# First window attention: the last four heads' scores split over both row halves, and values from 192-column products

### Which function is being tuned?

```python
def sparse_attn(y):                      # WIN = 64, NH = 12, dh = 16, D = 192
    nW = N // WIN
    qkv = (y @ qkv_w + qkv_b).reshape(B, nW, WIN, 3, NH, dh)
    q, k, v = (qkv[:, :, :, 0], qkv[:, :, :, 1], qkv[:, :, :, 2])
    scores = jnp.einsum('bwqhd,bwkhd->bwhqk', q, k) * dh ** (-0.5)
    a = jax.nn.softmax(scores, axis=-1)
    o = jnp.einsum('bwhqk,bwkhd->bwqhd', a, v).reshape(B, N, D)
    return o @ proj_w + proj_b
...
x = ff(x)
x = sparse_attn(x)
x = x + identity
```

### What does the change do?

Heads 8 to 11 are split: the last query and key product is drained into both row halves (four ScalarE operations for two), and two of these heads are spread in each half. A pair has then, in each row half, a product of 256 columns for four heads and one of 128 columns for two heads, and the results lie in another order, which `SLOTS` undoes. GpSimd spreads the last keys with 2 operations over 128 rows instead of 4 over 64. VectorE does the same for the first tile. The value products have 192 columns instead of 256.

```diff
--- before.py
+++ after.py
@@ -49,7 +49,9 @@
 NH, DH = 12, 16
 HM = DM // DH
 HK = DT // DH
-KB = 2 * HK
+KT = HK // 2
+KB = HK + KT
+SLOTS = (4, 0, 1, 2, 3, 5)
 GP, GPAD = 49, 64
 NE, MI = 16, 512
 SI = 1024
@@ -275,7 +277,7 @@
         assert work.at <= CONSTS - 4 * FF - KEYS
 
         kraw, heads_out = YT[:, 0, 0:TT], bias_pe
-        kraw_tail = YT[DT:P, 1, 0:TT]
+        kraw_tail = YT[:, 1, 0:TT]
 
         merged = Region(4 * TOK, 4 * TOK + PK * D + 2 * FF)
         wvg = merged.rounded("value_group_split", 4 * GROUP_COLS, s=4)
@@ -370,7 +372,7 @@
         tokidx = work(2).bitcast(I32)
         qbias = work(1)
         kmask_half = work(HK)
-        kbias2 = work(NH - HM)
+        kmask_tail = work(NH - HM)
         qbias2 = work(1)
 
         def c(name):
@@ -821,8 +823,8 @@
                 for r in range(2):
                     a = P * (2 * g + r)
                     for n, (w, x) in enumerate(PARTS):
-                        mm = pe.matmul(PS[:, item.bank, 2 * P * r:2 * P * r + 2 * P], ys[:, b, x, a:a + P],
-                                       win_part(w, 2 * D, 2 * P), start=n == 0, stop=n == 4)
+                        mm = pe.matmul(PS[:, item.bank, 2 * P * r:2 * P * r + D], ys[:, b, x, a:a + P],
+                                       win_part(w, 2 * D, D), start=n == 0, stop=n == 4)
                 mm.then_inc(w_fill.sem, 1)
 
             def win_scores(i, b, p):
@@ -833,13 +835,15 @@
                     pe.wait_ge(w_kb.sem, w_kb.done(2 * i + b))
                 pe.wait_ge(w_sub.sem, w_sub.done(pair - 1))
                 pe.sem_inc(met_pe, 1)
-                for rows, part, at in ((slice(0, DT), 0, 0), (slice(DT, P), 0, 0), (slice(DT, P), 1, HK)):
-                    bank, lo = (0, HK * WIN) if rows.start == 0 else (1, at * WIN)
-                    for r in range(2):
-                        img = 2 * p + r
-                        q = slice(WIN * img, WIN * img + WIN)
-                        o = PS[WIN * r:WIN * r + WIN, bank, lo:lo + HK * WIN].rearrange("p (h n) -> p h n", n=WIN)
-                        mm = pe.matmul(o, qT[b][rows, part, q], kbd[b][rows, img, at:at + HK, :], start=True, stop=True)
+                for part, at, heads, places in ((0, 0, HK, (HK, 0)), (1, HK, KT, (KT, HK))):
+                    for bank, rows in enumerate((slice(0, DT), slice(DT, P))):
+                        lo = places[bank] * WIN
+                        for r in range(2):
+                            img = 2 * p + r
+                            q = slice(WIN * img, WIN * img + WIN)
+                            o = PS[WIN * r:WIN * r + WIN, bank, lo:lo + heads * WIN].rearrange("p (h n) -> p h n", n=WIN)
+                            mm = pe.matmul(o, qT[b][rows, part, q], kbd[b][rows, img, at:at + heads, :],
+                                           start=True, stop=True)
                 mm.then_inc(w_s.sem, 1)
 
             def win_turn(i, b, p):
@@ -858,10 +862,10 @@
                 if p == 0:
                     for g in range(2):
                         pe.wait_ge(*win_item(i, b, WV + g).drained())
-                for hp in range(NH // 2):
+                for slot, hp in enumerate(SLOTS):
                     for r in range(2):
                         mm = pe.matmul(PS[WIN * r:WIN * r + WIN, 4, VW * hp:VW * hp + VW],
-                                       ETb[:, p % 2, P * hp + WIN * r:P * hp + WIN * r + WIN],
+                                       ETb[:, p % 2, P * slot + WIN * r:P * slot + WIN * r + WIN],
                                        vbd[:, b, 2 * p + r, hp, :], start=True, stop=True)
                 mm.then_inc(w_pv.sem, 1)
 
@@ -1348,9 +1352,12 @@
 
                 item = win_item(i, b, WQK)
                 act.wait_ge(*item.filled())
-                act.activation(kraw_tail, PS[DT:P, item.bank, :], ACT.Identity, bias=bcols[DT:P, _B["qk"]][:, 2:3])
-                act.activation(qT[b][DT:P, 1, :], PS[0:DT, item.bank, :], ACT.Identity,
-                               bias=qbias2[0:DT, 0:1], scale=float(DH) ** -0.5).then_inc(item.drain.sem, 1)
+                for rows in (slice(0, DT), slice(DT, P)):
+                    act.activation(kraw_tail[rows], PS[DT:P, item.bank, :], ACT.Identity, bias=bcols[DT:P, _B["qk"]][:, 2:3])
+                for rows in (slice(0, DT), slice(DT, P)):
+                    ins = act.activation(qT[b][rows, 1, :], PS[0:DT, item.bank, :], ACT.Identity,
+                                         bias=qbias2[0:DT, 0:1], scale=float(DH) ** -0.5)
+                ins.then_inc(item.drain.sem, 1)
 
             def win_q_main(i, b):
                 item = win_item(i, b, WQ)
@@ -1603,7 +1610,7 @@
             qk = bcols[:, _B["qk"]]
             dve.tensor_scalar(qbias, qk[:, 0:1], float(DH) ** -0.5, None, ALU.mult).then_inc(consts_ready, 1)
             dve.tensor_tensor(kmask_half, kmask[:, 0:HK], kmask[:, HK:HM], ALU.add).then_inc(consts_ready, 1)
-            dve.tensor_copy(kbias2, kmask[:, HK:HM]).then_inc(consts_ready, 1)
+            dve.tensor_tensor(kmask_tail[:, 0:KT], kmask[:, 0:KT], kmask[:, HM - KT:HM], ALU.add).then_inc(consts_ready, 1)
             dve.tensor_scalar(qbias2, qk[:, 2:3], float(DH) ** -0.5, None, ALU.mult).then_inc(consts_ready, 1)
 
 
@@ -1719,9 +1726,9 @@
             def win_spread_tails():
 
                 dve.wait_ge(*win_item(0, 0, WQK).drained())
-                for h in range(HK):
-                    ins = dve.tensor_scalar(kbd[0][DT:P, :, HK + h, :], kraw_tail.rearrange("p (i n) -> p i n", i=IPT),
-                                            kmask[DT:P, HK + h:HK + h + 1], None, ALU.mult)
+                for h in range(KT):
+                    ins = dve.tensor_scalar(kbd[0][:, :, HK + h, :], kraw_tail.rearrange("p (i n) -> p i n", i=IPT),
+                                            kmask_tail[:, h:h + 1], None, ALU.mult)
                 ins.then_inc(w_kb.sem, 1)
 
             ff_banks(ffs[0], False, weights_split)
@@ -1744,7 +1751,7 @@
                 return x.rearrange("p (h n) -> p h n", h=NH)
 
             def win_shift(pair, p):
-                s = heads(PS[:, 0:2, :].rearrange("p b n -> p (b n)")[:, HK * WIN:HK * WIN + NH * WIN])
+                s = heads(PS[:, 0:2, :].rearrange("p b n -> p (b n)")[:, KT * WIN:KT * WIN + NH * WIN])
                 dve.wait_ge(w_s.sem, w_s.done(pair))
                 dve.tensor_reduce(mx12[:, p % 2, :], s, AX, ALU.max).then_inc(w_mx.sem, 1)
                 dve.wait_ge(w_mx.sem, w_mx.done(pair))
@@ -2218,9 +2225,9 @@
                 pool.sem_inc(met_pool, 1)
                 pool.wait_ge(*win_item(i, b, WQK).drained())
                 pool.sem_inc(met_pool, 1)
-                for h in range(HK):
-                    ins = pool.tensor_scalar(kbd[b][DT:P, :, HK + h, :], kraw_tail.rearrange("p (i n) -> p i n", i=IPT),
-                                             kmask[DT:P, HK + h:HK + h + 1], None, ALU.mult)
+                for h in range(KT):
+                    ins = pool.tensor_scalar(kbd[b][:, :, HK + h, :], kraw_tail.rearrange("p (i n) -> p i n", i=IPT),
+                                             kmask_tail[:, h:h + 1], None, ALU.mult)
                 ins.then_inc(w_kb.sem, 1)
                 pool.wait_ge(w_kb.sem, w_kb.done(2 * i + b))
                 pool.sem_inc(met_pool, 1)
```

### What did one profiled run look like?

How to read it: one execution, slowest core, us unless ns; L and a number is a source line. 1 busy time by engine, 2 the same in 40 slices (tenths; PEclk the granted TensorE clock), 3 DMA queues, 4 the chain that set the end, 5 groups by cost and what they waited for, 6 DMA issues and landing times.

```text
span 1258.8 us, 23717 instructions
## 1 busy us (share of the span) xinstructions
PE 1187.1 (94%) x7590; PEld 963.8 (77%) x7590; DVE 753.6 (60%) x1658; ACT 606.3 (48%) x994; POOL 554.9 (44%) x414
## 2 busy tenths in 40 slices
PE   8999999899999999999799999999999999999980
PEld 7988886666667888888788888887777777777760
DVE  3775655666674655777455222234777777777755
ACT  0135554555555555454443222224666666666643
POOL 1454362878672444221033775000565555554540
PEclk9989999999999999999899999999999999999995
DMA  7690000000003000000000754414333333333326
GB/s 269 237 294 1 1 1 1 2 1 1 1 1 93 1 1 1 2 2 1 1 5 9 253 182 156 134 30 169 63 53 52 52 52 53 53 54 52 52 27 203
DMA packets 68788, 82.16 MB, mean 65 GB/s; under 512 B 17089, under 2 KB 62945, under 8 KB 65633
## 3 DMA queue, kind: packets, MB, share of 16 engines
q1 hardware_dynamic: 53552, 66.24, 17.0%
q0 software_dynamic: 14624, 14.36, 7.6%
q10 hardware_dynamic: 528, 0.39, 0.1%
HBM read 52.46 MB, written 28.51 MB: 64 GB/s over the span
## 4 chain that ended last, share of the span: by engine, by line
PE 60%; DMA 7%; issue 7%; DVE 6%; POOL 2%; ACT 1%; DVEq 0%; POOLq 0%; ACTq 0%; SPq 0%
PE PS L1149 11%; PE PS L1240 7%; DMA acc_rows<-mem 7%; PE PS L1160 6%; PE PS L748 4%; PE PS L1224 4%; PE PS L760 3%; PE PS L1214 2%; PE PS L1217 2%; PE PS L1213 2%; PE PS L1233 2%; PE PS L814 2%; PE PS L863 2%; PE PS L763 2%; PE PS L842 2%
## 5 line engine op out<-in xcount | busy, mean ns | idle before, releaser
L2353 POOL DMA_INDIRECT acc_rows<-mem x79 | 187.5, 2373 | 260.7 <-DMA acc_rows<-mem 252.9
L1149 PE MATMUL PS<-rows_split,shared_split 128*128 128x512 f32 x640 | 162.3, 402 | 0.0
L2028 DVE TENSOR_TENSOR ex_weights<-mem,ex_weights 128x1536 fp32r<-128x1536 f32 x79 | 138.9, 1758 | 29.8 <-ACT ex_weights L1496 29.8
L1675 DVE TENSOR_TENSOR ff_inner<-mem,ff_inner 128x512 fp32r<-128x512 f32 x96 | 80.0, 834 | 97.1 <-ACT ff_inner L1319 97.0
L1149 PEld LDWEIGHTS PS<-rows_split,shared_split 128*128 128x128 f32 x640 | 118.4, 188 | 21.6
L748 PE MATMUL PS<-x_split,ff_split 128*128 128x512 f32 x480 | 129.1, 399 | 1.1 <-ACT mem L1278 1.1
L1240 PE MATMUL PS<-mem 128*128 x632 | 123.8, 339 | 0.8 <-ACT mem L1538 0.8
L1496 ACT CAST ex_weights<-mem 128x1536 fp32r x79 | 116.7, 1477 | 14.4 <-issue 4.2
L1240 PEld LDWEIGHTS PS<-mem 128*128 128x128 f32 x632 | 100.5, 189 | 29.4 <-issue 29.4
L1314 ACT ACTIVATE mem<-PS,mem 128x512 f32<-128x512 f32 x96 | 66.2, 689 | 98.4 <-PE PS L748 95.3
L748 PEld LDWEIGHTS PS<-x_split,ff_split 128*128 128x128 f32 x480 | 90.2, 189 | 23.5 <-ACT mem L1278 1.6
(11 more groups left out here) (320 smaller groups left out, 2502.9 us busy)
## 6 DMA issues: line engine op xcount, KB each, us to landing
mem<-in_experts SPq DMA_DIRECT2D x16, 1152.0 KB, 9.2
mem<-in_patches SPq DMA_DIRECT2D x7, 1536.0 KB, 6.6
sorted_rows<-mem SPq DMA_DIRECT2D x1, 7742.0 KB, 32.0
mem<-sorted_rows SPq DMA_DIRECT2D x79, 96.0 KB, 1.9
mem<-acc_rows SPq DMA_DIRECT2D x8, 384.0 KB, 6.0
out_dram<-mem SPq DMA_DIRECT2D x8, 384.0 KB, 2.6
acc_rows<-mem SPq DMA_DIRECT2D x7, 384.0 KB, 2.8
mem<-sorted_rows SPq DMA_DIRECT2D x79, 32.0 KB, 1.8
```

What stands on the lines that cost most here:

```text
L1149: mm = pe.matmul(PS[:, 2 + 2 * (m % 2) + g, :], shs[:, w, g, P * m:P * m + P], sx[:, b, x, :], start=i == 0, stop=i == 4)
L1675: dve.tensor_tensor(inner[:, 1, :], s["hid"][:, n % 2, :], plain(inner[:, 0, :]), ALU.subtract)\
L2028: dve.tensor_tensor(ew[b][:, 1, :], mem[:, bass.ds(w, 3 * MI)], plain(ew[b][:, 0, :]), ALU.subtract)\
L2353: pool.indirect_dma_start(ACC, bass.IndirectOffsetOnAxis(ap=tokidx[:, b:b + 1], axis=0), ey[:, b, :], None, compute_op=ALU.add).then_inc(e ...
```

### How fast was the old version?

| | |
|---|---|
| median of 3 runs | 1260.83 us |
| the profiled execution, its own time | 1260.54 us |
| span in its profile | 1258.8 us |
| TensorE matmul busy over the span | 1187.1 us (94%) |
| VectorE, ScalarE, GpSimd busy over the span | 753.6, 606.3, 554.9 us |
| TensorE, VectorE, ScalarE, GpSimd busy in 238 to 374 us | 132.0, 91.4, 73.3, 107.5 us of 136.0 |

### What was expected?

TensorE was taken to set the window attention's time; per tile, 0.42 us from scores and 0.1 from value products, less 0.62 for ScalarE, lost about 0.1, some 1 us in all. Likeliest 1260.5 us, range 1253.5 to 1287.5.

### Did it help?

New time over old: 0.9964, so close to no change.

The kernel after takes 1256.95 us (median of 8 runs, 1255.86 to 1258.42) against 1260.76 us (8 runs, 1259.95 to 1261.45): ratio 0.9964, 95% interval 0.9955 to 0.9974, so it is faster by about 3.8 us. The profiled execution took 1256.1 us.

The account below looks back on a forecast made before the run.

Parts of the forecast that it names:

- The likeliest case: Whole kernel: no change beyond a fifth of a per cent, 1260.5 us; chance of same 0.36.
- off the path: GpSimd's shorter spreading of keys in the window attention: claimed not to set the time.
- a microsecond at the first tile on VectorE: Start of the window attention: the shorter spreading of keys may give back a microsecond on VectorE.
- Scores: Window attention on TensorE: a pair's 1.02 us falls by about 0.21 us, 6.8 us over 32 pairs.
- Value products: Window attention on TensorE: weight loading hides most narrowing of 118 ns products; 0 to 0.1 us a tile, 1 us in all.
- The row behind it: Profile evidence for value products: 16-column products behind 128-column weights come every 1.94/16, about 0.12 us.
- The rival: Value products: narrower rounded ones fall to plain f32 pace, 160 cost 33.5 us more, ending at 1287 us; slower overall 0.33.
- ScalarE: Second pair's copies behind two more drains: 0.75 us slack, 1.37 us work; values 0.62 us later, third pair's saving lost.
- VectorE: First pair in a tile: its score saving only lengthens TensorE's 0.48 us stop for VectorE.
- The steady tile as a whole: Per tile: savings 0.42 and 0.1 us less 0.62 us delay, about 0.1 us lost, some 1 us in all.

### Why was the prediction right and wrong?

The prediction held that all savings on TensorE would be eaten by waits and that the time would stay within 0.2% of before. The range held the time, but it was wide, 1253.5 to 1287.5 us, and says little for the mechanism. The likeliest case did not come true: the kernel took 1256.95 us against 1260.76, faster by 0.36% (ratio 0.9964, 0.9955 to 0.9974). "Steady tiles" are here the third to the seventh.

- **Main cause of the measured gain.** GpSimd spreads the last four heads' keys in two operations of 128 rows instead of four of 64, 3.10 us instead of 6.48 us. At the second tile, where GpSimd starts its part only after the first tile's first exponentials, TensorE had stood still for it twice, 1.63 us ahead of the scores and 1.36 us ahead of the query products; after, it does not. With the four operations put back in all tiles the changed kernel took 1260.21 us, ratio 0.9993 to before (0.998 to 1.0005); with two of the four operations left out for that one tile of the kernel before (two heads' keys stay zero there), and TensorE's work as it was, the ratio was 0.9965 (0.995 to 0.998). In the traces 3.06 of the 3.91 us gained in the window attention lie at the first two tiles.
- **The step that failed.** The prediction called the shorter spreading on GpSimd "off the path", but for a microsecond at the first tile on VectorE. At the second tile it was on the path, with 3.0 us of stops. In the steady tiles it was at the edge of it: in the kernel before, the next tile's query products start 0.06 to 0.14 us behind GpSimd's last operation, and the way from them through the drain of the keys, the spreading and the splitting of tokens to the next ones takes 21.32 us, the time of a steady tile. No score is a part of that loop. With four operations put back in all tiles of the changed kernel a steady tile took 21.32 us again, shorter scores or not; with two it takes 21.24, and GpSimd is 3.4 us ahead. VectorE's spread for the first tile did shrink (1.69 to 0.88 us), but had then to wait for the two more drains of ScalarE; in place of the microsecond, the first scores come 4.04 us after the first value product instead of 4.33.
- **Scores.** Said: 0.21 us less a pair, by the columns of the fuller row half. Measured: 1.02 to 0.81 us. The Trainium skill, TensorEngine Tiling (Array Packing), Key Properties, says that different tiles of the array can load weights and multiply in parallel; the trace agrees, with 16 records in 0.81 us where the four quarters of the array get equal shares, and 12 in 1.02 us where they do not.
- **Value products.** Said: the load of 128 columns of weights hides most of the narrowing, so of 118 ns a product at most 0.1 us a tile is saved, 1 us in all. Measured: 109 to 111 ns, 0.18 us a tile. The term was too small by about half. The row behind it, 16 products of 16 columns in 1.94 us, holds the last one's latency; the loads of their weights took 1.87 us, and less 0.19 us for the last one the other 15 came every 0.112 us, not every 0.12. None of it shortened the kernel by itself: that part alone in the kernel before gave a ratio of 1.0001 (0.9988 to 1.0013). The rival, a fall of the rounded product to the pace of plain f32 with 33.5 us more, did not come true: 192 columns are not slower here than 256. Steady tiles stayed at 21.32 us, as TensorE then waited for GpSimd. The Trainium skill, TensorE: Matmul & The Clock Gate, LDWEIGHTS (loading the stationary operand), puts a weight load at the number of its columns over 1.2, which is an estimate of 107 ns for 128 columns; the spacing of 109 to 111 ns agrees with a pace set by that load.
- **ScalarE.** Said: 0.75 us of slack against 1.37 us of drains delays the second pair's values by 0.62 us, and the third pair's saving is lost with it. Measured: a stop of 0.79 us in each of six tiles, close to 0.62 + 0.21 = 0.83. With the two more drains left out after the second tile, steady tiles fell from 21.24 to 20.39 us and the kernel took 1252.92 us, ratio 0.9942 to before (0.9923 to 0.996); put into the kernel before, they cost 0.49 us a tile and a ratio of 1.0031 (1.0019 to 1.0043). This step held.
- **VectorE.** Said: the first pair's saving only lengthens its stop of 0.48 us. Measured: 0.60 to 0.69 us where it had been 0.39 to 0.48.
- **The steady tile as a whole.** Said: about 0.1 us lost. Measured: 0.08 us gained, 21.32 to 21.24 us. TensorE's work is about 1.0 us less (four pairs at 0.21 us, value products 0.18 us), and 0.79 and 0.2 us come back as stops for ScalarE and VectorE. That the sum came out near the measured tile is in part luck, for it left out GpSimd's loop, which with the old spreading would have held the tile at 21.32 us even without the drains' cost; this last is worked out from the traces, not tried.

What was not tried: the drains in another place of ScalarE's order, which would show how much of the 0.85 us a tile can be had with the full work; and fewer drains together with four spreading operations.

### What carries over to other kernels?

Read the slack of every engine that a change touches at the start of a pipeline as well as in its steady part: an engine that is idle for microseconds in each steady tile (GpSimd for some 3.5 us ahead of its casts and spreads) can still hold up the second one, and a single stop there can be worth more than a shortening of every tile. Idle time is not slack: compare the end of the engine's last operation with the start of what it releases. Here the two were 0.13 us apart, and no list of waits showed it. When work is balanced on the busiest engine by copying data twice, look at the operation that stands behind the copies in the order of the engine that makes them: here 1.37 us of more drains in each tile took back nearly all of what its four shorter score groups had saved.

### What else the runs showed of the chip

The start of the window attention varies with TensorE's clock. In the execution of after, TensorE stood still for 1.42 us ahead of the first tile's second group of value products, and the granted clock stayed at full speed (1.00 from 205 to 230 us). In that of the same kernel with the two more drains left out after the second tile it stood still for the same 1.42 us at the same place, a microsecond later the clock fell to 0.50 until past 210 us, and it was there again in the first tile's last pair, after a stop of 1.75 us for ScalarE. The row of the second time (busy us of TensorE, its weight loads, VectorE, ScalarE, GpSimd; then the granted clock):

```profile
222.00:224.00 2.00, 2.00 (x18) 1.52 (x11) 1.10 (x2) 0.00 (x0) 2.00 (x2) 0.50 0.00 0
```

The 16 score records took 1.56 us there instead of 0.88. In the kernel before with 192-column products the clock was at 0.50 from 214 to 217 us, after a stop of 1.61 us ahead of the first scores. 0.50 is the lower of the two levels, 1.2 GHz of 2.4. The Trainium skill, TensorE: Matmul & The Clock Gate, Part 1: The HAM clock gate (the "warmup" mystery), says that the gate looks at recent activity in time with a clock of its own and not with the kernel; the trace agrees in so far as the same stop cost the full speed in one execution and not in another. Of the same kernel's start, up to the second tile's first scores, it made 24.20 us where 22.42 had been at full speed; in the kernel before with 192-column products it cost nothing that can be seen (24.55 us against 24.56), where the slower work took up a stop of 0.65 us ahead of the second pair's scores. So the steady tiles, all at 1.00, are the better measure of a change's mechanism, and the start only between executions that kept full speed.
